# Graph network layer: who splits W2, who computes the batch norm columns, and the order of work at two seams

### What is the reference?

```python
def _bn(h, gamma, beta):
    m = h.mean(axis=0)
    v = h.var(axis=0)
    return gamma * (h - m) * jax.lax.rsqrt(v + BN_EPS) + beta

agg = segment_sum(x[src], dst)
h = (1.0 + eps) * x + agg                     # x: 3125 x 256
h = elu(_bn(h @ W1 + b1, g1, beta1))          # 512 channels
h = elu(_bn(h @ W2 + b2, g2, beta2))          # 1024 channels
h = elu(_bn(h @ W3 + b3, g3, beta3))          # 512 channels
return h @ W4 + b4                            # 256 channels
```

### Which lines change?

- VectorE computes the second half of chunk 5's input before it waits for the maximum of W2, not after.
- W2 is split by ScalarE (high part, scaled in the same instruction, after its first five chunks of layer one) and VectorE (low part, scaled in the same instruction). GpSimd keeps the split of W3.
- In the batch norm of layers one and three, GpSimd does the power of -1/2 alone; VectorE does the rest. Layer two keeps its columns on GpSimd.
- At the seam of layers one and two, VectorE weaves statistics, scales and first inputs of layer two; TensorE finishes the last chunk of layer one one output tile at a time, one tile behind in the second half of the input; and layer two begins with the products that need the high part alone.

```diff
@@ GpSimd
-            pool.wait_ge(wscale_ready[2], 2)
-            for k in range(K1):
-                split_weights(2, k)
+            def root(l, m):
+                one = slice(m, m + 1)
+                pool.wait_ge(var_ready[l], m + 1)
+                pool.tensor_tensor(bn_rstd[:, one], bn_var[:, one], minus_half[:, 0:1], ALU.pow).then_inc(rstd_ready[l], 1)
             for m in range(K1):
-                scale_shift(1, m)
+                root(1, m)
...
             for m in range(K3):
-                scale_shift(3, m)
+                root(3, m)
@@ ScalarE
-            with act.Fori(0, DC + 1) as c:
+            with act.Fori(0, W2_CHUNKS) as c:
+                z1_out(c)
+            act.wait_ge(wscale_ready[2], 2)
+            for k in range(K1):
+                act.activation(hi_w[2][:, k, :], raw_w[2][:, k, :], ACT.Identity, scale=w_scale[2][:, k:k + 1]).then_inc(w_hi[2], 1)
+            for c in range(W2_CHUNKS, DC + 1):
                 z1_out(c)
@@ VectorE
+            def variance(l, m):
+                dve.wait_ge(bn_aggregated[l], m + 1)
+                dve.tensor_scalar(bn_var[:, m:m + 1], bn_mv[:, m, 1:2], BN_EPS, None, ALU.add).then_inc(var_ready[l], 1)
+            def shift(l, m):
+                one = slice(m, m + 1)
+                dve.wait_ge(rstd_ready[l], m + 1)
+                mark(dve.tensor_scalar(bn_minus[:, one], bn_rstd[:, one], gamma[l][:, one], -1.0, ALU.mult, ALU.mult))
+                mark(dve.tensor_scalar(bn_scale[:, one], bn_rstd[:, one], gamma[l][:, one], None, ALU.mult))
+                sync()
+                dve.tensor_scalar(bn_shift[:, one], bn_mv[:, m, 0:1], bn_minus[:, one], beta[l][:, one], ALU.mult, ALU.add).then_inc(bn_ready[l], 1)
...
                 if c == W2_CHUNKS:
                     weight_top(2, w2_in)
+                u_half(1, c)
+                if c == W2_CHUNKS:
                     weight_scale(2)
-                u_half(1, c)
-            for m in range(K1):
-                last_stats(1, m, K1, counted=K1)
+                    dve.wait_ge(wscale_ready[2], 2)
+                    for k in range(K1):
+                        dve.wait_ge(w_hi[2], k + 1)
+                        dve.scalar_tensor_tensor(lo_w[2][:, k, :], raw_w[2][:, k, :], w_scale[2][:, k:k + 1], hi_w[2][:, k, :],
+                                                 op0=ALU.mult, op1=ALU.subtract).then_inc(w_lo[2], 1)
...
                 for m in range(len_m[l]):
                     last_stats(l, m, 8)
+                    if l == 3:
+                        variance(3, m)
+                        shift(3, m)
...
-            elu(2, 0, range(K1))
+            for m in range(K1):
+                last_stats(1, m, K1, counted=K1)
+                variance(1, m)
+                if m > 0:
+                    shift(1, m - 1)
+                if m > 1:
+                    elu(2, 0, [m - 2])
+            shift(1, K1 - 1)
+            elu(2, 0, range(K1 - 2, K1))
@@ TensorE
             def linear1_last():
-                for k in range(DK):
-                    pe.wait_ge(u_out[1], 2 * DC + 3 + k)
-                    for m in range(K1):
...
+                for k in range(DK - 1):
+                    part(k, 0)
+                for m in range(K1):
+                    if m + 1 < K1:
+                        for k in range(DK - 1):
+                            part(k, m + 1)
+                    part(DK - 1, m)
...
-            dense_chunk(2, 0, low, 0, before=linear1_evicted)
+            def high_first(k, ms):
+                pe.wait_ge(w_lo[2], k + 1)
+                pe.wait_ge(hi_ready[2], k + 1)
+                for m in ms:
+                    linear1_evicted(m)
+                    for n, wt in enumerate((hi_w, lo_w)):
+                        pe.matmul(ps[m][:, 0:DW], wt[2][:, k, m * P:(m + 1) * P], act_hi[:, k, :], start=(n == 0), stop=False)
+                pe.wait_ge(act_ready[2], k + 1)
+                for m in ms:
+                    pe.matmul(ps[m][:, 0:DW], hi_w[2][:, k, m * P:(m + 1) * P], act_lo[:, k, :], start=False, stop=False)
+            for m in low:
+                pe.wait_ge(z_out[2], m + 1)
+            high_first(0, low)
+            dense_chunk(2, 0, low, 0, ks=range(1, K1), before=linear1_evicted)
```

More of the change, by code:

```diff
@@ L295, in gnn_two_layer_program @@
         x1b_done = sem("x1b_done")
-        wmax_ready, wmax_out, wrow_in, wscale_ready, w_scaled = ({l: sem(f"{n}{l}") for l in (2, 3)} for n in ("wmax_ready", "wmax_out", "wrow_in", "wscale_ready", "w_scaled"))
+        wmax_ready, wmax_out, wrow_in, wscale_ready = ({l: sem(f"{n}{l}") for l in (2, 3)} for n in ("wmax_ready", "wmax_out", "wrow_in", "wscale_ready"))
+        w3_scaled = sem("w3_scaled")
         w1_in, w2_in, w3_in, w4_in = sem("w1_in"), sem("w2_in"), sem("w3_in"), sem("w4_in")
@@ L306, in gnn_two_layer_program @@
         bn_aggregated = {l: sem(f"bn_aggregated{l}") for l in (1, 2, 3)}
+        var_ready = {l: sem(f"var_ready{l}") for l in (1, 3)}
+        rstd_ready = {l: sem(f"rstd_ready{l}") for l in (1, 3)}
         bn_ready = {l: sem(f"bn_ready{l}") for l in (1, 2, 3)}
@@ L551, in split_weights @@
             def split_weights(l, k):
-                pool.tensor_scalar(raw_w[l][:, k, :], raw_w[l][:, k, :], w_scale[l][:, k:k + 1], None, ALU.mult).then_inc(w_scaled[l], 1)
-                pool.wait_ge(w_scaled[l], k + 1)
+                pool.tensor_scalar(raw_w[l][:, k, :], raw_w[l][:, k, :], w_scale[l][:, k:k + 1], None, ALU.mult).then_inc(w3_scaled, 1)
+                pool.wait_ge(w3_scaled, k + 1)
                 pool.tensor_copy(hi_w[l][:, k, :], raw_w[l][:, k, :]).then_inc(w_hi[l], 1)
@@ L790, in _ @@
             HALF = K2 // 2
-            act.wait_ge(wscale_ready[2], 2)
             with act.Fori(0, DC) as c:
@@ L1428, in linear1_last, with part @@
             def linear1_last():
-                for k in range(DK):
+                def part(k, m):
                     pe.wait_ge(u_out[1], 2 * DC + 3 + k)
-                    for m in range(K1):
[L1433 to L1437, removed]
+                    if k == 0:
+                        pe.wait_ge(z_out[1], K1 * DC + m + 1)
+                    ins = first_product(k, m, k == 0, k == DK - 1)
+                    if k == DK - 1:
+                        ins.then_inc(lin[1], 1)
+                for k in range(DK - 1):
[5 more added lines that the diff above has]
+                    part(DK - 1, m)
             pe.sem_inc(built, 1)
```

### What did one profiled run look like?

The page is one execution under the profiler, slowest core; times in us unless marked ns, Lnnn a source line. Parts: engine busy times, 40 slices in busy tenths (PEclk is TensorE's granted clock), DMA queues, the critical chain, the costliest instruction groups (busy, mean ns, idle before and its releaser), DMA issues.

```text
span 794.6 us, 16879 instructions
## 1 busy us (share of the span) xinstructions
PE 737.8 (93%) x4834; PEld 480.7 (60%) x4834; DVE 521.4 (66%) x1348; ACT 444.3 (56%) x879; POOL 189.6 (24%) x301
## 2 busy tenths in 40 slices
PE   2977999899899998999999896999999999999897
PEld 2744877677677784665666563555555555555586
DVE  6688999799799421211213235877767898888684
ACT  3868888788688520110111024665665687775793
POOL 4600144333333322000000195049005300000300
PEclk9989999999999999999999997999999999999999
DMA  7000011111111143000002020000000100000043
GB/s 206 9 16 1 15 48 42 42 40 47 35 46 45 61 140 102 1 1 1 0 0 106 3 70 36 1 3 0 0 0 1 47 1 0 0 27 1 0 152 125
DMA packets 33702, 29.26 MB, mean 37 GB/s; under 512 B 8713, under 2 KB 31658, under 8 KB 33644
## 3 DMA queue, kind: packets, MB, share of 16 engines
q1 hardware_dynamic: 28358, 23.29, 9.6%
q10 hardware_dynamic: 5286, 5.30, 2.0%
HBM read 19.09 MB, written 9.49 MB: 36 GB/s over the span
## 4 chain that ended last, share of the span: by engine, by line
PE 66%; DVE 11%; issue 7%; POOL 6%; DMA 4%; ACT 3%; DVEq 1%; ACTq 1%; SPq 0%; POOLq 0%
PE ps L1460 31%; PE ps L1268 12%; PE ps L1274 5%; PE ps L1510 4%; DVE oh_key L955 4%; PE ps L1363 4%; PE ps L1241 3%; PE ps L1415 3%; POOL counts L552 1%; DMA feat_dram<-hl 1%; DVE oh_b L949 1%; POOL counts L556 1%; POOL ln_tmp L532 1%; ACT counts L683 1%; DMA wmax_dram<-w 1%
## 5 line engine op out<-in xcount | busy, mean ns | idle before, releaser
L683 ACT ACTIVATE counts<-ps 128x350 f32 x392 | 163.8, 492 | 28.6 <-PE ps L1366 12.1
L1274 PE MATMUL ps<-feat,counts 128*128 128x256 f16 (+1 forms) x1250 | 165.3, 274 | 1.8 <-DVE feat L871 0.9
L1268 PE MATMUL ps<-counts,feat 128*128 (+1 forms) x700 | 134.8, 353 | 2.0 <-DMA feat<-feat_dram 1.1
L1460 PE MATMUL ps<-act_hi,counts 128*128 128x448 f16 x448 | 123.2, 357 | 7.5 <-issue 7.5
L1274 PEld LDWEIGHTS ps<-feat,counts 128*128 (+2 forms) x1250 | 110.6, 98 | 22.6 <-issue 2.7
L1363 PE MATMUL ps<-oh_key,oh_b 128*128 128x350 f16 x392 | 96.7, 317 | 15.9 <-ACT counts L683 13.3
L767 ACT ACTIVATE e_buf<-counts,bn_shift,bn_scale 128x448 f32 (+1 forms) x112 | 84.8, 757 | 47.8 <-DVE t_buf L1121 26.6
L1268 PEld LDWEIGHTS ps<-counts,feat 128*128 128x128 f16 x700 | 67.6, 98 | 65.3 <-issue 2.4
L759 ACT ACTIVATE counts<-ps,bias 128x448 f32 x28 | 17.7, 636 | 158.6 <-PE ps L1415 158.6
L955 DVE TENSOR_SCALAR oh_key<-iota_key,t_key 128x350 f16<-128x350 f16 x392 | 101.9, 323 | 0.0
L940 DVE TENSOR_SCALAR u_hi<-ps 128x448 fp32r<-128x448 f32 x14 | 8.7, 623 | 120.6 <-PE ps L1415 74.1
(11 more groups left out here) (177 smaller groups left out, 1013.6 us busy)
## 6 DMA issues: line engine op xcount, KB each, us to landing
counts<-in_L_gnn_W_dram SPq DMA_DIRECT2D x2, 2048.0 KB, 7.8
counts<-in_x_dram ACTq DMA_DIRECT2D x4, 768.0 KB, 9.6
xt<-in_x_dram SPq DMA_DIRECT2D x24, 128.0 KB
x_dram<-xt SPq DMA_DIRECT2D x24, 128.0 KB, 1.7
feat_dram<-hl SPq DMA_DIRECT2D x23, 128.0 KB, 1.9
last_rows<-x_dram SPq DMA_DIRECT2D x4, 384.0 KB, 3.5
last_rows<-x_dram SPq DMA_DIRECT2D x3, 512.0 KB, 4.5
out_dram<-last_rows SPq DMA_DIRECT2D x3, 512.0 KB, 3.2
```

The lines of the kernel that those rows point to most:

```text
L683: act.activation(counts[:, :, bass.ds(first, WIN)], ps[t % BANKS][:, 0:KEYS].rearrange("p (a w) -> p a w", w=WIN), ACT.Copy).then_inc(wind ...
L1268: pe.matmul(ps[6 + f][:, 0:w], feat1[:, s, part * D + f * P:part * D + (f + 1) * P], flat_counts[:, bass.ds(s * AW + col, w)], start=(s == ...
L1274: pe.matmul(ps[6 + b][0:w, 0:D], flat_counts[:, bass.ds(s * AW + tile * P, w)], feat[:, s, part * D:(part + 1) * D], start=(s == 0 and par ...
L1460: ins = pe.matmul(ps[bank + m][:, 0:DW], wt[l][:, k, cols], a[:, slot, :], start=(start and n == 0), stop=(stop and n == 2))
```

### How fast was the old version?

| | value |
|---|---|
| time, median of three runs | 795.98 us (794.32 to 797.09) |
| the profiled execution | 796.4 us, span 794.6 us |
| TensorE busy | 737.8 us (93%) |
| VectorE busy | 521.4 us (66%) |
| ScalarE busy | 444.3 us (56%) |
| GpSimd busy | 189.6 us (24%) |
| mean granted TensorE clock | 0.979 |

### What was predicted before the run?

TensorE was taken to bound the kernel, so its restart at a seam counts. Layer two starting 7.7 us earlier, with no gain between layers three and four, takes 796.0 to 788.3 us; range 786.3 to 791.0.

### What happened to the run time?

The edit saved 1.1% of the run time.

The changed kernel takes 787.07 us, the median of five runs (786.23 to 789.50), against 795.98 us for the kernel before beside it. The ratio is 0.9892, with a 95% interval of 0.987 to 0.9914, which is 8.6 us of 796 (6.9 to 10.3). The profiled execution took 786.23 us with a span of 784.2 us; its mean granted clock was 0.990 against 0.979.

What follows compares the result with a forecast made beforehand.

Steps and rivals of the forecast that it cites:

- The fetch: Sixth column group of layer one: VectorE's input ahead of the wait for W2's maximum gives 4.0 us together.
- TensorE's wait: Before the sixth column group of layer one: TensorE stood 2.59 us; the product starts about 2.6 us earlier.
- the clock drop behind it: Sixth group of layer one: its 24 matmuls took 6.4 us against 5.02 undisturbed; 1.4 us come back.
- The seam of layers one and two: Between layers one and two: first matmul of layer two at 475.9, 7.7 us earlier than 483.62.
- The W2 split on the other engines: End of layer one: VectorE and ScalarE hold the split, 6 to 7 us, within about 9.6 us under an aggregation.
- The half clock at the start of layer two: Start of layer two: the remaining gap of some 4 us still costs the half clock, as before.
- The seam of layers three and four: Between layers three and four: last input of layer four within 0.7 us of 748.67, at no gain.
- VectorE's four waits for a root: Layer three's batch norm columns: VectorE stands still four times some 0.8 us; each column gets about 0.4 us shorter.

### Why was the prediction right?

It forecast 788.3 us with a range of 786.3 to 791.0; the changed kernel takes 787.07 us. The seam and the size of the gain came out as forecast. Two steps on TensorE's clock did not, and one gain was booked without its condition.

**The main cause.** Two paths ended at layer two almost together. One went from the largest value of W2 through DRAM to GpSimd, which split W2 into float16 pairs for 24.7 us and only then turned to batch norm; the other went through TensorE, which had lost 4.2 us to a wait for VectorE, held by the same value, and to the lower clock behind that wait. Each hid the other. Moving VectorE's input computation ahead of the wait, alone, gave 797.61 us against 797.23, no gain. Taking the split off GpSimd, alone, gave 796.01 against 797.23. Both together gave 790.61 against 797.23, a ratio of 0.9917: 6.6 us (interval 4.2 to 9.0) of the 8.6 us of the whole change. The two parts must leave together.

**The fetch: right in size, silent on its condition.** The prediction booked 4.0 us for TensorE's wait (2.6) and the clock drop behind it (1.4). The trace has 2.76 and 1.46 us. But the prediction did not say that this gain needs the split to leave GpSimd: alone it was worth nothing, and the sum held because the same change also took the split away.

**The seam of layers one and two: right.** The prediction had the first matmul of layer two 7.7 us earlier; it came 7.47 us earlier, counted from the last group of matmuls ahead of the change. 4.22 us of that is the earlier end of layer one. In the rest, the split's leaving made the stretch from the last aggregation to layer two 1.39 us shorter (22.70 to 21.31 us), and all that the change does there made it 3.25 us shorter (to 19.45). With TensorE's order alone put back it was 20.85 us, so of the last 1.86 us TensorE's order gives 1.40 and VectorE's columns and weaving 0.46. The kernel with the order put back took 789.89 us against 787.97, but the intervals of the two overlap, and in its profiled execution a lower clock in layer four is part of the loss; counted at layer four's first matmul, ahead of that, it was 2.1 us behind (308.33 against 306.18). So the traces, one of each kernel, put the order at 1 to 2 us, and the timed runs agree without showing it alone.

**The W2 split on the other engines: right in size.** The prediction expected 6 to 7 us, without a duration that bears this; the trace has 6.1 us. It expected them under the 9.6 us of an aggregation; 3.3 us of them lay under the 24 matmuls of layer one before it and 2.8 us under the aggregation, and TensorE waited for nothing there. A piece took ScalarE and VectorE about 1.1 and 1.2 us, and GpSimd 2.86, 1.04 and 2.14 us in its three steps. The Trainium skill, in "GPSIMD Engine Reference", section "Engine selection", sends elementwise work on a tile to VectorE and puts GpSimd at about twice its time for two inputs; the 2.14 us against 1.2 agree.

**The half clock at the start of layer two: a step that failed.** The prediction said that the remaining gap still costs the half clock there, as before. The clock did drop, but it cost nothing. With the mean granted clock at 0.66, the first twelve matmuls and any wait after them took 4.16 us (474.17 to 478.33); in an execution that kept the clock at 1.00, of the kernel with layer three's columns back on GpSimd and otherwise the same, they took 4.15 us (476.24 to 480.39), 1.72 of them a wait for the second input. A second profile of the changed kernel has 4.15 us as well (475.88 to 480.03). What bounds this stretch is VectorE, which hands over the second input at 478.18, 3.54 us after the first at 474.64.

**The seam of layers three and four: right on the wait, wrong on the clock.** The prediction expected the last input within 0.7 us of where it was, and no gain. From the first aggregation of statistics to that input it is 14.11 us against 13.80, so VectorE's four waits for a root (0.66 to 0.68 us each, 0.8 expected) nearly cancel the shorter columns. With these columns put back on GpSimd the ratio was 0.9889 against 0.9892 for the whole change. What was missed is the clock behind the seam, on which the prediction had no term: the 150 matmuls took 33.60 us before and 32.64 us after. That 0.96 us is why the end of the profiled execution gained 8.42 us and not 7.5. It is of the size by which the measured time lies below the forecast (1.2 us).

**What stays open** is whether this part belongs to the change. In all five profiles of kernels whose layer three columns GpSimd computes, the clock fell at this seam, whose longest gap is 2.25 to 2.27 us, and the 150 matmuls took 33.41 to 35.50 us. The changed kernel, whose longest gap there is 1.95 us, kept the full clock in both of its profiles, and had a mean of at least 0.989 in nine of ten executions, where the kernel before had 0.979 to 0.987. But with TensorE's order put back and VectorE's columns kept, the clock fell to 0.50 after a gap of 1.94 us. So VectorE's columns may help to keep the clock, and they don't ensure it. The mean clock over a whole execution also holds the gaps at layers one and two, so it doesn't settle the question.

### What carries over to other kernels?

Where a chain of waits runs through a slow helper engine for 25 us, look for the second path that ends beside it before booking a gain: compare when the helper starts its next task with when that task's input was ready. Here GpSimd began its first batch norm step at 478.04 us and VectorE had finished the statistics for it at 476.21; the difference of 1.8 us, not the 24.7 us, was what the helper alone could give back (1.4 us of it came), and the other path's gain showed only once the helper's work had left too. When a value makes a trip through DRAM, let the engine that waits for it first do what others need from it.

### What did the runs show of the hardware?

- The trip of one value through DRAM, a write of 128 values of 4 bytes and a broadcast read, took 11.9 us in one execution and 13.5 us in two others with the same transfers; the write alone was 7.49 us in one and 9.15 us in another. With the fetch moved alone, where GpSimd's split waits for the value, the first matmul of layer two came 1.6 us later than before, as much as the trip was longer. In the changed kernel the split still waits for the value, but it is done at 457.54 us and first used at 474.17.
- A gap does not always cost the clock. A gap of 3.87 us in front of layer two was followed by half speed (eight matmuls in 2.94 us), and one of 3.88 us in front of the same matmuls by full speed (1.67 us). The Trainium skill, in "TensorE: Matmul & The Clock Gate", section "What's actually happening", has the clock follow how busy TensorE has been recently. The traces agree as far as they go: both executions had the same instructions up to there, so the length of the gap alone does not decide it.
- GpSimd's power of -1/2 on one column took 0.55 to 0.57 us in all eight cases of layers one and three in the changed kernel. In the kernel before it took 0.99 and 1.08 us in one case of each of these layers, each time while VectorE ran an instruction with two operands in SBUF; layer two, whose columns did not change, has one case of 0.99 us in both kernels. The Trainium skill, in "SBUF — State Buffer", section "Who interferes with whom", says that such an instruction contends with a GpSimd instruction that reads SBUF; the trace agrees. At the seam of layers three and four VectorE stands still while the root runs, so no such instruction runs beside it.
